# Coefficients padded to 80 rows and transposed ids to 128 in DRAM, the second coefficients asked for before the digits' write

**Profiler page.** The page is one execution under the profiler, slowest core; times in us unless marked ns, Lnnn a source line. Parts: engine busy times, 40 slices in busy tenths (PEclk is TensorE's granted clock), DMA queues, the critical chain, the costliest instruction groups (busy, mean ns, idle before and its releaser), DMA issues.

```text
span 222.0 us, 3434 instructions
## 1 busy us (share of the span) xinstructions
PE 182.5 (82%) x1238; PEld 141.9 (64%) x1238; DVE 124.0 (56%) x203; ACT 96.9 (44%) x348; POOL 133.7 (60%) x144
## 2 busy tenths in 40 slices
PE   0826008999999997797988897997989999999993
PEld 0601005444435353597988797797887899999882
DVE  2352004568666698876598399479439507345215
ACT  2700015344457642864683773394542513314230
POOL 3777716777777777777727777777777775000000
PEclk9955555999999999999999999999999999999999
DMA  6469999995679251392196395152111111000000
GB/s 225 128 227 296 278 295 387 395 290 177 183 227 301 74 170 25 108 338 65 28 357 253 54 405 199 30 192 55 24 29 24 27 27 24 3 0 0 0 3 1
DMA packets 12254, 32.87 MB, mean 148 GB/s; under 512 B 3320, under 2 KB 4679, under 8 KB 11086
## 3 DMA queue, kind: packets, MB, share of 16 engines
q1 hardware_dynamic: 7886, 28.19, 37.4%
q0 software_dynamic: 4352, 4.47, 9.1%
HBM read 32.57 MB, written 0.08 MB: 147 GB/s over the span
## 4 chain that ended last, share of the span: by engine, by line
PE 63%; DVE 14%; DMA 13%; ACT 5%; issue 3%; SPq 1%; DVEq 0%; ACTq 0%
PE h_ps L1050 24%; DMA rows<-in_coef 8%; PE looked_ps L991 6%; PE h_ps L960 5%; DVE strip_sums L572 4%; DMA kept<-in_ids_T 4%; PE h_ps L1083 4%; PE zt_ps L971 3%; PE sel_ps L960 3%; PE a_ps L951 3%; PE zt_ps L1026 3%; PE h_ps L1187 3%; DVE z L638 2%; PE h_ps L951 2%; PE zt_ps L982 2%
## 5 line engine op out<-in xcount | busy, mean ns | idle before, releaser
L481 POOL DMA_INDIRECT rows<-in_tbl,ids_sb x136 | 132.9, 978 | 52.3 <-issue 40.3
L1050 PE MATMUL h_ps<-zt_hi,w_hi 128*128 128x256 f32 x168 | 47.4, 282 | 1.3 <-DVE zt_lo L646 1.3
L1050 PE MATMUL h_ps<-zt_hi,w_lo 128*128 128x256 f32 x168 | 46.8, 279 | 0.0
L1050 PE MATMUL h_ps<-zt_lo,w_hi 128*128 128x256 f32 x168 | 46.8, 279 | 0.0
L1050 PEld LDWEIGHTS h_ps<-zt_hi,w_hi 128*128 128x128 f32 x168 | 31.5, 188 | 2.7 <-issue 2.4
L1050 PEld LDWEIGHTS h_ps<-zt_lo,w_hi 128*128 128x128 f32 x168 | 31.5, 188 | 0.3
L1050 PEld LDWEIGHTS h_ps<-zt_hi,w_lo 128*128 128x128 f32 x168 | 31.5, 188 | 0.0
L601 DVE SCALAR_TENSOR_TENSOR kept<-low_spread,const_sb,h_ps 96x512 f32<-96x512 uint8 (+1 forms) x24 | 17.7, 742 | 12.0 <-PE h_ps L960 12.0
L834 ACT ACTIVATE piece<-piece 128x64 f32<-128x64 f32 x100 | 24.0, 246 | 0.0
L572 DVE TENSOR_REDUCE strip_sums<-piece 128x24 f32<-128x1536 f32 (+1 forms) x12 | 21.2, 1767 | 0.0
L790 ACT ACTIVATE onehot<-a_ps 128x512 fp32r<-128x512 f32 x24 | 14.3, 595 | 14.8 <-PE a_ps L951 14.2
(11 more groups left out here) (125 smaller groups left out, 316.4 us busy)
## 6 DMA issues: line engine op xcount, KB each, us to landing
piece<-in_small SPq DMA_DIRECT2D x9, 1024.0 KB, 14.9
piece<-in_stream SPq DMA_DIRECT2D x8, 800.0 KB, 5.7
piece<-in_stream SPq DMA_DIRECT2D x8, 768.0 KB, 5.1
rows<-in_tbl,ids_sb POOLq DMA_INDIRECT x136, 3.1
piece<-in_w SPq DMA_DIRECT2D x2, 768.0 KB, 13.2
low_spread<-low_dram SPq DMA_DIRECT2D x6, 192.0 KB, 18.2
low_spread<-low_dram SPq DMA_DIRECT2D x3, 256.0 KB, 23.5
piece<-in_w SPq DMA_DIRECT2D x1, 512.0 KB, 6.5
```

The lines of the kernel that those rows point to most:

```text
L481: nc.gpsimd.indirect_dma_start(out=rows[:, slot, t, f * D:(f + 1) * D], out_offset=None, in_=tables[f], in_offset=bass.IndirectOffsetOnAxi ...
L1050: last = nc.tensor.matmul(out_ap, lhs[a][:, k, m * P:(m + 1) * P], rhs[b][:, k * NB:(k + 1) * NB], start=(k == 0 and (a, b) == terms[0]), ...
```

**Old kernel.**

- median of 3 runs: 223.93 us
- the profiled execution's own time: 223.83 us
- its span in the profile: 222.0 us
- mean granted TensorE clock: 0.939 of full speed
- busy: TensorE, VectorE, ScalarE, GpSimd: 182.5, 124.0, 96.9, 133.7 us
- moved by DMA: 32.87 MB, mean 148 GB/s

**Reference program.**

```python
def _L0_rec_ref(x):
    s = jnp.sum(x, axis=-1)
    return s[:, _ROW] * s[:, _COL]
e = jnp.stack([tbl_0[ids[:, 0]], ..., tbl_38[ids[:, 38]]], axis=1)   # (2048, 39, 64)
z = _L0_rec_ref(e).reshape(2048, -1)
h = jnp.concatenate([z, dense_ctx], axis=1)
h = jnp.maximum(h @ W_top1 + b_top1, 0.0)
h = jnp.maximum(h @ W_top2 + b_top2, 0.0)
y = h @ W_top3
```

**Change tried.** The host pads the coefficients from 67 rows to 80 and the transposed ids from 39 rows to 42, of which the low digits' load takes 32 fields instead of 29: as (field, quarter) rows 128 instead of 116. The digits' DRAM buffer grows to the same 128 rows. The second coefficients' transfer is issued after the streamed fields' ids and before the wait for the digits, instead of after the second spread. Conversions on ScalarE still take 67 rows.

```diff
--- before.py
+++ after.py
@@ -109,6 +109,10 @@
 LOOK = NG - X
 NL = NF - LOOK
 KF = 2 * NL + 1
+
+
+KF_ROWS = 16 * -(-KF // 16)
+LOW_FIELDS = 32
 BASE = [sum(len(g) for g in GROUPS[:q]) for q in range(NQ)]
 
 
@@ -165,7 +169,7 @@
             return ctx.enter_context(nc.semaphore(name))
 
 
-        low_dram = nc.dram_tensor("low_dram", [F, T * P], u8, kind="Internal").ap()
+        low_dram = nc.dram_tensor("low_dram", [LOW_FIELDS, T * P], u8, kind="Internal").ap()
         high_dram = nc.dram_tensor("high_dram", [X, T * P], u8, kind="Internal").ap()
 
         ids_sb = sb("ids_sb", [P, T, NF], i32)
@@ -206,8 +210,8 @@
         LOW_DIGITS = LOW_IDS + QB
         feat = early[:, 0:DIGITS].rearrange("p (t k) -> p t k", k=KF)
         digits = early[:, DIGITS:LOW_IDS].bitcast(i32).rearrange("p (t k) -> p t k", k=NL)
-        low_ids = early[0:QUADS * F, LOW_IDS:LOW_DIGITS].bitcast(i32)
-        low_digits = early[0:QUADS * F, LOW_DIGITS:LOW_DIGITS + QB // 4].bitcast(u8)
+        low_ids = early[0:QUADS * LOW_FIELDS, LOW_IDS:LOW_DIGITS].bitcast(i32)
+        low_digits = early[0:QUADS * LOW_FIELDS, LOW_DIGITS:LOW_DIGITS + QB // 4].bitcast(u8)
         high_ids = looked_T[0:QUADS * X, :].bitcast(i32)
 
         s = sb("s", [P, T, NF + ND])
@@ -412,13 +416,14 @@
                     piece_in[n % PIECE_SLOTS], 16)
 
             sp.dma_start(ids_sb[:, :, :], ids.rearrange("(p t) f -> p t f", t=T)).then_inc(ids_in, 16)
-            sp.dma_start(coef_raw[0:KF, 0:COEF_FIRST * P], coef[:, 0:COEF_FIRST * P]).then_inc(coef_in[0], 16)
+            sp.dma_start(coef_raw[0:KF_ROWS, 0:COEF_FIRST * P], coef[:, 0:COEF_FIRST * P]).then_inc(coef_in[0], 16)
             load_piece(0)
-            sp.dma_start(low_ids, ids_T[NG:NF, :].rearrange("f (c b) -> (f c) b", b=QB)).then_inc(
+            sp.dma_start(low_ids, ids_T[NG:NG + LOW_FIELDS, :].rearrange("f (c b) -> (f c) b", b=QB)).then_inc(
                 low_ids_in, 16)
             sp.dma_start(const_sb[:, :], const).then_inc(const_in, 16)
             sp.dma_start(high_ids, ids_T[LOOK:NG, :].rearrange("f (c b) -> (f c) b", b=QB)).then_inc(
                 high_ids_in, 16)
+            sp.dma_start(coef_raw[0:KF_ROWS, COEF_FIRST * P:], coef[:, COEF_FIRST * P:]).then_inc(coef_in[1], 16)
 
             sp.wait_ge(low_digits_made, 1)
             sp.dma_start(low_dram.rearrange("f (c b) -> (f c) b", b=QB), low_digits).then_inc(
@@ -429,9 +434,6 @@
                 sp.dma_start(low_spread[0:unit_rows(q), q, :],
                              low_dram[START[q]:START[q] + WIDTH[q], :].unsqueeze(0).broadcast_to(
                                  (SMALL_LOW, WIDTH[q], T * P))).then_inc(low_in[q], 16)
-                if q == 1:
-                    sp.dma_start(coef_raw[0:KF, COEF_FIRST * P:], coef[:, COEF_FIRST * P:]).then_inc(
-                        coef_in[1], 16)
                 if 1 <= q and q + 1 < NQ:
                     load_piece(q + 1)
             sp.wait_ge(high_digits_made, 2)
@@ -1270,7 +1272,7 @@
 
 def coefficients():
 
-    c = np.zeros((KF, NU, P), np.int16)
+    c = np.zeros((KF_ROWS, NU, P), np.int16)
 
     def put(u, at, feature, v):
         c[feature, u, at] = 2 * v
@@ -1286,7 +1288,7 @@
     for i in range(X):
         for p in range(STREAM_LOW):
             put(NQ + i, p, streamed_column(i) - LOOK, p - STREAM_LOW // 2)
-    return c.reshape(KF, -1)
+    return c.reshape(KF_ROWS, -1)
 
 
 def constants():
@@ -1339,7 +1341,9 @@
         padded[:table.shape[0]] = table
         stream[i] = padded.reshape(STREAM_ROWS, STREAM_LOW, D).transpose(1, 0, 2).reshape(P, -1)
     ids = np.asarray(inputs["ids"])[:, ORDER]
-    args = [put("ids", ids), put("ids_T", ids.reshape(P, T, NF).transpose(2, 1, 0).reshape(NF, T * P)), put("dense_ctx", inputs["dense_ctx"]),
+    ids_T = np.zeros((NG + LOW_FIELDS, T * P), ids.dtype)
+    ids_T[:NF] = ids.reshape(P, T, NF).transpose(2, 1, 0).reshape(NF, T * P)
+    args = [put("ids", ids), put("ids_T", ids_T), put("dense_ctx", inputs["dense_ctx"]),
             [put(f"tbl_{f}", inputs[f"tbl_{f}"]) for f in GATHERED],
             put("small", small), put("stream", stream),
             put("coef", coefficients()), put("const", constants()),
```

**Estimate beforehand.** It took the kernel to be bound, where the change acts, by the second coefficients' transfer: 13.9 + 1.0 - 3 = 12 us off 223.9, so 212 us, 8 times in 10 between 208 and 218.

**Outcome.** Change in run time: -7.2%.

The changed kernel takes 207.69 us (median of 4 runs, 205.15 to 211.4) against 223.73 us: ratio 0.9276, 95% interval 0.9217 to 0.9335. Measured again beside other kernels it took 208.94 us (6 runs, 207.06 to 211.61), ratio 0.9296 (0.9205 to 0.9387).

What follows compares the result with a forecast made beforehand.

Steps and rivals of the forecast that it cites:

- one transfer bounded the front: Front of the kernel: the second coefficients land after 16.95 us, ScalarE idles 20.8 us, TensorE is 13.1 us without work.
- nothing behind it would take the gain back: Rival denied: early, larger coefficients delay first piece and digits' write, spreads become the wait, 225 us; slower given 0.02.
- the transposes would start at 20.2 us (13.9 us earlier): Second table's transposes on TensorE: start near 20.2 instead of 34.1 us, after the second piece's sums and copy; 13.9 us.
- 1 us more for digits that are made earlier: Ids' load at 128 rows stops trailing; digits come at most 1.2 us earlier, counted as 1.0 us in the sum.
- 3 us taken off for digits and pieces that would come too late: Earlier turns may wait for digits landing some 18 us after issue, and for pieces in the same queue: minus 3 us.
- the gathers need not bind: GpSimd loses its coefficient wait too; last gather, issued at 185.35 us, can follow a kernel 12 us ahead.
- when the queue has room until the digits are written: Second coefficients, asked for at about 3 us behind the first piece, land by 12 us, so the whole wait goes.

**Why the prediction was right in its direction and short in its size.**

The main cause: the coefficients' transfer of 67 rows was slow by its row count, and at 80 rows it isn't. Issued at the same place of the queue, it took 16.95 us with 67 rows and 6.57 us with 80. The padding alone (of coefficients and ids, with the order as before) brought the kernel from 224.38 to 210.67 us. Asking for the coefficients early, without padding, brought it only to 216.93 us. Both together give 207.69 us of 223.73, and that kernel with its coefficients at 79 rows instead of 80 takes 215.71. The prediction had 212 us, 12 us off; measured are 16. The wait that vanished is ScalarE's 20.8 us for these coefficients, behind which stood the copy of sums that TensorE needed for the second table.

The traces add up if each is cut at two marks, the first transposes of table sums (four at L982 before, L984 after) and the second:

| kernel, one traced execution each | first transposes at, us | to the second, us | from there to the end, us | span, us |
|---|---|---|---|---|
| before | 34.10 | 7.07 | 180.83 | 222.0 |
| changed, first trace | 21.75 | 5.36 | 182.49 | 209.6 |
| changed, fastest trace | 18.52 | 4.44 | 180.84 | 203.8 |
| changed, another | 20.66 | 4.83 | 180.81 | 206.3 |
| changed, the slowest | 22.16 | 5.46 | 182.18 | 209.8 |
| order alone | 27.98 | 4.43 | 180.69 | 213.1 |
| padding alone | 21.88 | 6.67 | 181.95 | 210.5 |
| changed, coefficients at 67 rows | 25.08 | 5.15 | 180.77 | 211.0 |
| changed, coefficients at 79 rows | 27.50 | 4.95 | 180.95 | 213.4 |
| changed, ids at 116 rows | 22.88 | 4.42 | 180.80 | 208.1 |

The whole change lies ahead of the second mark. What follows takes 180.7 to 181.0 us in the seven executions whose granted clock stays at 1.00 from 41 to 200 us. In the other three the clock fell later (to 0.89 between 105 and 120 us in two, to 0.97 between 140 and 200 us with the padding alone), and they took 1.1 to 1.7 us longer. Point by point:

- **That one transfer bounded the front, and that nothing behind it would take the gain back: right.** The table shows it: the 180.83 us of the kernel before return as 180.84 in the fastest trace of the changed one.
- **That the transposes would start at 20.2 us (13.9 us earlier), once the sums of the second piece are copied: right in its mechanism and its size.** They start at 18.5 to 22.2 us in four traces. The second piece now sets them: its sums start at 15.12 to 18.64 us, 17.50 before. The prediction held this fixed; when this piece of 1 MB lands moves by 3.5 us from one execution to another, and with it more than half of the spread of the changed kernel's times.
- **1 us more for digits that are made earlier: right in size.** The digits' write is issued at 10.75 to 10.93 us in three traces and 9.09 in the fastest, 11.91 before. It can't be told from the piece's own spread in the start of the transposes.
- **3 us taken off for digits and pieces that would come too late: wrong, and this is the step that failed.** It took over the landing time of the kernel before, 18.2 us from issue to landing for a spread. In the changed kernel it is 11.2 us, and 10.3 in the fastest trace. VectorE's wait for the first spread (4 to 6 us) is over before the transposes start; after 20 us neither VectorE nor TensorE's matmuls wait for a spread or a small piece. Part of the old delay was the slow transfer itself, which the same change cured: with the padding alone and the order as before, a spread lands after 12.2 us. With that term at 0, the prediction's own sum is 14.9 us off, 209.
- **Left out, so put at nothing: the first turns themselves went faster.** Before, TensorE had stood 13.1 us at the transposes and then ran its first turns at a mean granted clock of 0.61 of full speed between 34 and 41 us (the window below); a pair of selecting matmuls took 0.85 us there and 0.47 later. From the first transposes to the second it took 7.07 us, and 4.44 to 5.46 in the changed kernel: 1.6 to 2.6 us won. In the trace whose time, 208.09 us, is nearest to the median, the transposes are 13.44 us earlier and this adds 2.24: 15.7 us, the difference of its span. In the fastest trace it is 15.6 + 2.6 = 18.2 us. The long stand alone doesn't make the turns slow: with the padding alone TensorE waited only 1.9 us there, and the stretch took 6.67 us. In that kernel and in the one before, the second piece's sums were taken ahead of the wait; where they stand right ahead of the transposes, part of the slow matmuls lies before the first mark. This is read from the traces and no run tried it.
- **That the gathers need not bind: right.** The last is issued at 177.1 us in the fastest trace, 185.35 before, and VectorE waits 0.6 us in all for gathered rows.
- **What the prediction didn't see is why the transfer was slow.** It laid the whole gain of the coefficients on the order: asked for at about 3 us, "when the queue has room until the digits are written", they would be there by 12 us. With the order alone, 67 rows asked for at 3 us landed only at 20.4, and the digits' write and the second piece landed at about 21 and 24 us behind them. Had the change been the order alone, the same argument, without the ids' 1 us, would have forecast 213 us for a kernel that takes 216.93: that the transposes start so near to 20.2 us is owed to the padding, for which the prediction had given no reason. That 67 rows took 16.95 us for 184 KB, while 1 MB pieces landed in about 15, was in the trace before and should have been asked about. The same goes for the ids' load, whose last microseconds ran at 40 GB/s and a DMA share of 0.16.

The window of the kernel before (us, then busy of TensorE, its weight loads, VectorE, ScalarE and GpSimd, granted clock, DMA share, GB/s):

```profile
34.00:41.00 7.00, 6.89 (x24) 3.88 (x24) 2.97 (x6) 2.92 (x7) 5.48 (x6) 0.61 1.02 400
```

Why the count matters: with 79 rows instead of 80, the coefficients and the digits' write landed only at about 21 us and a 1 MB piece at 23.9, while the DMA engines were 0.22 busy at 56 GB/s between 16 and 22 us. The packets in the traces, one for each row of the second coefficients, show the transfer on one engine: the 67 packets of the kernel before run one after another from 18.52 to 31.22 us (two at a time for 0.2 us in all), and so do 79; of 80, up to 11 to 15 run at a time, and all lie within 2.5 to 4.3 us. What was issued behind the slow transfer landed late too; that it waited for its share on that one engine fits the traces, which don't name a packet's engine. The Trainium skill, "DMA: Bandwidth & Descriptors", section "Why a DMA increments its semaphore by 16 and not by 1", states the rule: a transfer uses the largest number of engines up to 16 that divides the slowest dimension of both sides. By it 67 and 79 rows run on one engine, 80 on all 16 and 116 on four. The traces with 67, 79 and 80 rows agree: one packet at a time with 67 and 79, up to 15 with 80. That 116 rows run on four was not read from any trace.

What stays open: what the ids' 128 rows are worth. Without them the changed kernel took 212.07 us, 3 to 4 us more, of which the later digits explain 0.5 to 0.7 beside three of its four traces. Nor was it tried what makes the landing of the first pieces vary from one execution to the next.

**What to carry to other kernels.**

When a small transfer takes longer than a large one in the same queue, look at its row count before its place in the order: padding 67 rows to 80 in DRAM, a fifth more bytes, turned 16.95 us into 6.57. An unevenly spread transfer should above all not be moved ahead of others, since here the write behind it took 8.4 to 10.3 us to land instead of 1.5, and the 1 MB piece 10.8 to 12.9 instead of 5.5 to 7.4. And latencies read beside such a transfer are no measure of what the queue does without it.

**What the runs showed of the hardware that was not expected.**

- A 64 KB write to DRAM lands in 1.5 us, and in 8.4 us when a transfer of 67 rows was issued 7 us ahead of it. The DMA engines were 0.19 busy from 16 to 20 us, the stretch in which it landed.
- The granted clock in the records doesn't always tell how fast TensorE is. One execution of the changed kernel shows 1.00 (2.4 GHz) from 14 to 40 us, yet its first pairs of selecting matmuls, from 21.3 us on, take 0.85 us each and those after 24.6 us 0.47, as in the first trace, which shows 0.5 (1.2 GHz) up to 22 us. Windows and chain of that execution:

```profile
20.00:26.00 6.00, 6.00 (x24) 3.77 (x24) 3.37 (x8) 2.99 (x5) 4.48 (x6) 1.00 1.03 318
```

```profile
23.44 0.85 PE h_ps L962 x2
...
24.57 0.46 PE sel_ps L962 x2
```

The Trainium skill, "TensorE: Matmul & The Clock Gate", section "Seeing it yourself", warns that the clock's events in a trace have been seen to be unreliable; this execution agrees.
